# A three-layer feature-crossing network on one core: the head of the program reordered, layer 1's low weight parts formed from SBUF

## What was changed

- SP issues the copies of layer 0's weights to DRAM scratch before its half of the small tables, not after; the mirrored copy becomes a flat copy, whose rows are read with a stride.
- ACT issues the load of layer 1's weights before its half of the small tables.
- ACT writes only the high part of each bank of layer 1's weights, no second copy into a PSUM bank; VectorE takes the low part from the weights and the high part, both in SBUF.
- The small tables are grouped in triples whose ids are equally spaced where that can be; one-hot comparisons are made for all tables of one size at once, mask and product of a pick become one instruction for each table, and a pick's three reductions one instruction where the spacing is equal.
- VectorE makes the six picks after the low parts of banks 4 to 9, one after each, not before all of them.
- The high part of layer 0's weights (ACT) moves behind the cast of x0 and two of its rotations; their low part (VectorE) moves behind the first products.

```diff
@@ -33,7 +33,9 @@
+TRIPLES = ((2, 16, 30), (10, 13, 38), (21, 22, 23), (31, 33, 35), (5, 17, 29), (3, 14, 24))
...
@@ -127,10 +129,10 @@
-        small = sorted((f for f in range(F) if tables[f].shape[0] <= SMALL_ROWS * SMALL_PER), key=lambda f: tables[f].shape[0])
+        small = [f for triple in TRIPLES for f in triple]
-        assert all(tables[f].shape[0] == SMALL_ROWS * q for f, q in zip(small, per)) and len(small) % PICK == 0
-        assert all(len(set(per[k:k + PICK])) == 1 for k in range(0, len(small), PICK))
+        assert all(tables[f].shape[0] == SMALL_ROWS * q for f, q in zip(small, per)) and max(per) <= SMALL_PER
+        assert per == sorted(per) and all(len(set(per[k:k + PICK])) == 1 for k in range(0, len(small), PICK))
...
@@ -200,7 +202,9 @@
-        w0_twice = nc.dram_tensor("w0_twice", (2, F, 2 * F, M), FP32).ap()
+        w0_cols = nc.dram_tensor("w0_cols", (F, F + ROT - 1, M), FP32).ap()
+        w0_rows = nc.dram_tensor("w0_rows", ((F + ROT - 1) * F, M), FP32).ap()
...
@@ -278,7 +281,9 @@
-        PICK_STEPS = 2 + 2 * PICK
+        ONEHOT_STEPS = sum(1 if b - a == c - b else PICK for a, b, c in TRIPLES) + len(row_no) + 1
+        even = [c - b == b - a for a, b, c in TRIPLES]
+        pick_steps = [1 + PICK + (1 if e else PICK) for e in even]
...
@@ -377,20 +382,20 @@
         def _(sp):
             sp.dma_start(ids_all[:, 0, :], ids[0:P, :]).then_inc(ids0_in, 16)
             sp.dma_start(ident[:], c_ident).then_inc(ident_in, 16)
+
+            src = w0.rearrange("(f g) m -> f g m", g=F)
+            sp.dma_start(w0_cols[:, 0:F, :], src).then_inc(w0_in, 16)
+            sp.dma_start(w0_cols[:, F:F + ROT - 1, :], src[:, 0:ROT - 1, :]).then_inc(w0_in, 16)
+            for first, n in ((0, F), (F, ROT - 1)):
+                sp.dma_start(w0_rows[F * first:F * (first + n), :].rearrange("(p r) m -> p (r m)", p=F),
+                             w0[0:F * n, :].rearrange("(p r) m -> p (r m)", p=F)).then_inc(w0_in, 16)
             load_small(sp, range(0, n_small, 2))
-
-            for mirrored in range(2):
-                src = w0.rearrange("(g f) m -> f g m" if mirrored else "(f g) m -> f g m", g=F)
-                for first, n in ((0, F), (F, ROT - 1)):
-                    sp.dma_start(w0_twice[mirrored, :, first:first + n, :], src[:, 0:n, :]).then_inc(w0_in, 16)
             sp.wait_ge(w0_in, 16 * 4)
-            for mirrored, dst in ((0, va), (1, vb)):
+            for flat, row, step, dst in ((w0_cols.rearrange("f g m -> (f g) m"), F + ROT, 1, va), (w0_rows, F + 1, F, vb)):
                 for r in range(RPC):
                     n = len(range(r, ROT, RPC))
-
-                    flat = w0_twice[mirrored].rearrange("f g m -> (f g) m")
-                    rows = bass.AP(tensor=flat.tensor, offset=flat.offset + r * M,
-                                   ap=[[(2 * F + 1) * M, F], [RPC * M, n], [1, M]])
+                    rows = bass.AP(tensor=flat.tensor, offset=flat.offset + r * step * M,
+                                   ap=[[row * M, F], [RPC * step * M, n], [1, M]])
                     sp.dma_start(dst[F * r:F * (r + 1), 0:n, :], rows).then_inc(v_in, 16)
             sp.dma_start(ids_all[:, 1:GROUPS, :], ids[P:B, :].rearrange("(j p) f -> p j f", p=P)).then_inc(ids_in, 16)
             sp.wait_ge(zeroed, 3)
...
@@ -541,12 +546,11 @@
                 if 0 <= n - len(small_banks) < TURNS:
                     pe.wait_ge(onehot_copied, n - len(small_banks) + 1)
                 elif n >= len(small_banks):
-
-                    pe.wait_ge(pick_step, (n - len(small_banks) - TURNS) * PICK_STEPS + 2 + PICK)
+                    pe.wait_ge(pick_step, sum(pick_steps[:n - len(small_banks) - TURNS]) + 1 + PICK)
 
             def look_up():
 
-                pe.wait_ge(onehot_step, n_small + 2)
+                pe.wait_ge(onehot_step, ONEHOT_STEPS)
                 for n in range(TURNS):
                     bank_is_seen(n)
                     for k, i in enumerate(range(TURN * n, min(n_small, TURN * (n + 1)))):
...
@@ -719,8 +723,8 @@
 
         @block.scalar
         def _(act):
+            act.dma_start(w1_stage, w1.rearrange("(f g) m -> g f m", g=M)).then_inc(w1_in, 16)
             load_small(act, range(1, n_small, 2))
-            act.dma_start(w1_stage, w1.rearrange("(f g) m -> g f m", g=M)).then_inc(w1_in, 16)
 
             def permute(g, q):
 
...
@@ -798,13 +802,7 @@
             for u in range(BANKS):
                 fs = bank_features(u)
                 cols, n = slice(fs[0] * M, (fs[-1] + 1) * M), len(fs) * M
-                reach(act, w1_lo_ready, u - RING + 1)
                 act.activation(w1_hi[:, cols], w1_stage[:, cols], ACT.Copy).then_inc(w1_hi_ready, 1)
-                act.activation(u_ps[u % RING][:, 0:n].bitcast(F32R), w1_stage[:, cols], ACT.Copy).then_inc(w1_bank_ready, 1)
-            act.wait_ge(v_prep, CHUNKS + 2)
-            for c in range(CHUNKS):
-                last = act.activation(v_hi[0:rows_of(c), c, :], vs[0:rows_of(c), c, :], ACT.Copy)
-            last.then_inc(v_hi_ready, 1)
             permute(0, 0)
             act.wait_ge(w1_lo_ready, BANKS)
             act.wait_ge(xp_ready, 1)
...
@@ -812,6 +810,10 @@
                 rotate_x0(lambda out, x: act.activation(out, x, ACT.Copy), c).then_inc(xr_act, 1)
                 if c == XR_ACT[0]:
                     copy_xt(0)
+            act.wait_ge(v_prep, CHUNKS + 2)
+            for c in range(CHUNKS):
+                last = act.activation(v_hi[0:rows_of(c), c, :], vs[0:rows_of(c), c, :], ACT.Copy)
+            last.then_inc(v_hi_ready, 1)
             copy_xt(1)
             for c in XR_ACT[2:]:
                 rotate_x0(lambda out, x: act.activation(out, x, ACT.Copy), c).then_inc(xr_act, 1)
...
@@ -897,40 +899,53 @@
             dve.memset(dense_t[:], 0.0).then_inc(zeroed, 1)
             dve.memset(wt1_sb[:, 3, :], 0.0).then_inc(zeroed, 1)
             dve.wait_ge(ids0_in, 16)
-            dve.tensor_copy(ids_f, ids_all[:, 0, :]).then_inc(onehot_step, 1)
+            for n, (a, b, c) in enumerate(TRIPLES):
+                if even[n]:
+                    dve.tensor_copy(ids_f[:, PICK * n:PICK * (n + 1)], ids_all[:, 0, a:c + 1:b - a]).then_inc(onehot_step, 1)
+                else:
+                    for k, f in enumerate((a, b, c)):
+                        dve.tensor_copy(ids_f[:, PICK * n + k:PICK * n + k + 1], ids_all[:, 0, f:f + 1]).then_inc(onehot_step, 1)
             dve.wait_ge(counted, 2 * len(row_no) + 1)
-            dve.wait_ge(onehot_step, 1)
-            for i, f in enumerate(small):
-                dve.tensor_scalar(not_before[:, i, :], row_no[per[i]], ids_f[:, f:f + 1], None, ALU.is_le).then_inc(onehot_step, 1)
-            dve.wait_ge(onehot_step, n_small + 1)
+            dve.wait_ge(onehot_step, ONEHOT_STEPS - len(row_no) - 1)
+            for q in row_no:
+                i, n = per.index(q), per.count(q)
+                dve.tensor_tensor(not_before[:, i:i + n, :], row_no[q].unsqueeze(1).broadcast_to([P, n, SMALL_ROWS + 1]),
+                                  ids_f[:, i:i + n].unsqueeze(2).broadcast_to([P, n, SMALL_ROWS + 1]), ALU.is_le).then_inc(onehot_step, 1)
+            dve.wait_ge(onehot_step, ONEHOT_STEPS - 1)
             dve.tensor_tensor(onehot, not_before[:, :, 0:SMALL_ROWS], not_before[:, :, 1:SMALL_ROWS + 1],
                               ALU.subtract).then_inc(onehot_step, 1)
-            for n in range(PICKS):
+
+            def pick_rows(n):
+
                 q, w = per[PICK * n], widths[PICK * n]
                 bank = small_banks[(TURNS + n) % len(small_banks)][:, 0:PICK * w].rearrange("p (i w) -> p i w", w=w)
-                mask = q_mask[:, 0:PICK * q].rearrange("p (i q) -> p i q", q=q)
                 rows = picked_q[:, 0:PICK * q * D].rearrange("p (i q d) -> p i q d", q=q, d=D)
-                done = n * PICK_STEPS
+                done = sum(pick_steps[:n])
                 dve.wait_ge(block_ready, n + 1)
                 reach(dve, pick_step, done)
-                dve.tensor_copy(first_row, bank[:, :, w - 1]).then_inc(pick_step, 1)
+                dve.tensor_tensor(in_block, ids_f[:, PICK * n:PICK * (n + 1)], bank[:, :, w - 1], ALU.subtract).then_inc(pick_step, 1)
                 dve.wait_ge(pick_step, done + 1)
                 for k in range(PICK):
-                    f = small[PICK * n + k]
-                    dve.tensor_scalar(mask[:, k, :], q_no[:, 0:q], first_row[:, k:k + 1], ids_f[:, f:f + 1],
-                                      ALU.add, ALU.is_equal).then_inc(pick_step, 1)
+                    dve.scalar_tensor_tensor(rows[:, k], q_no[:, 0:q].unsqueeze(2).broadcast_to([P, q, D]), in_block[:, k:k + 1],
+                                             bank[:, k, 0:q * D].rearrange("p (q d) -> p q d", d=D),
+                                             ALU.is_equal, ALU.mult).then_inc(pick_step, 1)
                 dve.wait_ge(pick_step, done + 1 + PICK)
```

(38 more changed lines are left out.)

## The computation

```python
e = stack([tbl_f[ids[:, f]] for f in range(39)], axis=1)   # (1024, 39, 16), from 39 tables
x0 = xk = e
for W in (f0, f1, f2):                   # (39*39, 128), (128*39, 128), (128*39, 128)
    z = einsum('bfd,bgd->bfgd', x0, xk).reshape(b, f * g, d)
    xk = einsum('bpd,pm->bmd', z, W)
    outs.append(xk)
z = sum(concatenate(outs, axis=1), axis=-1)
h = concatenate([z, dense_ctx], axis=1)
h = maximum(h @ W_top1 + b_top1, 0)
h = maximum(h @ W_top2 + b_top2, 0)
y = h @ W_top3                           # (1024, 1)
```

## The kernel as it stood

| | before |
|---|---|
| median of 3 runs | 1316.27 us |
| the profiled execution's own time | 1316.82 us |
| its span in the profile | 1314.0 us |
| busy: TensorE, VectorE, GpSimd, ScalarE | 96%, 88%, 74%, 62% |
| granted TensorE clock, mean | 0.99 |
| chain that ended last | PE 82%, DVE 7%, POOL 4%, ACT 2%, issue 2% |

### Its profile

How to read it: one execution, slowest core, us unless ns; L and a number is a source line. 1 busy time by engine, 2 the same in 40 slices (tenths; PEclk the granted TensorE clock), 3 DMA queues, 4 the chain that set the end, 5 groups by cost and what they waited for, 6 DMA issues and landing times.

```text
span 1314.0 us, 22890 instructions
## 1 busy us (share of the span) xinstructions
PE 1260.3 (96%) x6027; PEld 1029.3 (78%) x6027; DVE 1160.9 (88%) x3682; ACT 816.3 (62%) x2502; POOL 975.9 (74%) x965
## 2 busy tenths in 40 slices
PE   3699999999999999999999999999999999999998
PEld 3466776788878888788887888878887888878886
DVE  7699999999889988999889998899989998899970
ACT  2567866675566755667556765667556675566543
POOL 7588788878788688877888788886878865465640
PEclk8799999999999999999999999999999999999999
DMA  6451232213221231213322132211312123120201
GB/s 197 117 152 38 56 83 63 54 23 87 57 58 44 45 88 40 59 30 70 70 48 59 24 85 62 56 50 30 91 43 61 37 57 79 39 55 24 36 1 17
DMA packets 107429, 78.30 MB, mean 60 GB/s; under 512 B 52337, under 2 KB 80145, under 8 KB 107221
## 3 DMA queue, kind: packets, MB, share of 16 engines
q1 hardware_dynamic: 95456, 71.18, 21.5%
q0 software_dynamic: 9408, 2.43, 2.1%
q10 hardware_dynamic: 2434, 3.23, 0.9%
HBM read 16.24 MB, written 4.94 MB: 16 GB/s over the span
## 4 chain that ended last, share of the span: by engine, by line
PE 82%; DVE 7%; POOL 4%; issue 2%; ACT 2%; DVEq 0%; POOLq 0%; ACTq 0%
PE u_ps L620 56%; PE x_ps L595 10%; PE post_ps L649 5%; PE post_ps L640 5%; DVE parts L975 4%; PE post_ps L659 2%; POOL parts L366 2%; PE post_ps L667 1%; DVE z_lo L859 1%; POOL xg L478 1%; DVE z_ps L868 1%; PE post_ps L536 1%; ACT parts L831 1%; DVE parts L971 1%; PE u_ps L640 1%
## 5 line engine op out<-in xcount | busy, mean ns | idle before, releaser
L975 DVE SCALAR_TENSOR_TENSOR parts<-u_ps,xp,parts 128x128 f32<-128x128 f32 x2816 | 779.8, 341 | 75.9 <-PE u_ps L620 69.4
L831 ACT ACTIVATE parts<-u_ps,xp 128x128 f32<-128x128 f32 x1920 | 551.9, 372 | 368.2 <-PE u_ps L620 364.6
L366 POOL TENSOR_TENSOR parts<-parts 128x1024 f32<-128x1024 f32 x508 | 621.3, 1223 | 195.5 <-ACT parts L831 107.6
L620 PE MATMUL u_ps<-w_hi,x_hi 128*128 128x512 f32 (+1 forms) x1280 | 557.2, 435 | 5.3 <-DVE parts L975 3.4
L620 PE MATMUL u_ps<-w_hi,x_lo 128*128 128x512 f32 (+1 forms) x1280 | 497.0, 388 | 0.0
L620 PE MATMUL u_ps<-w_lo,x_hi 128*128 128x512 f32 (+1 forms) x1280 | 495.7, 387 | 0.0
L478 POOL DMA_INDIRECT xg<-tbl,ids_all x294 | 282.3, 960 | 91.4 <-issue 61.7
L620 PEld LDWEIGHTS u_ps<-w_hi,x_hi 128*128 128x128 f32 x1280 | 241.8, 189 | 66.3 <-DVE parts L975 22.5
L620 PEld LDWEIGHTS u_ps<-w_hi,x_lo 128*128 128x128 f32 x1280 | 240.3, 188 | 49.2
L620 PEld LDWEIGHTS u_ps<-w_lo,x_hi 128*128 128x128 f32 x1280 | 242.5, 189 | 39.0
L760 ACT ACTIVATE z_hi<-z_ps 117x512 fp32r<-117x512 f32 (+1 forms) x217 | 131.0, 604 | 61.4 <-DVE z_ps L868 56.0
(11 more groups left out here) (106 smaller groups left out, 632.6 us busy)
## 6 DMA issues: line engine op xcount, KB each, us to landing
x_rot<-xt SPq DMA_DIRECT2D x620, 78.0 KB
x2r<-x SPq DMA_DIRECT2D x256, 32.0 KB
xg<-tbl,ids_all POOLq DMA_INDIRECT x294
x_rows<-xp SPq DMA_DIRECT2D x8, 320.0 KB, 4.2
blk<-x_rows SPq DMA_DIRECT2D x128, 20.0 KB
w_twice<-L_rec_f SPq DMA_DIRECT2D x2, 760.5 KB
wt_sb<-W_top SPq DMA_DIRECT2D x1, 768.0 KB, 5.6
w_twice<-L_rec_f SPq DMA_DIRECT2D x2, 370.5 KB
```

The lines of the kernel that those rows point to most:

```text
L366: eng.tensor_tensor(s[:, to:to + count], s[:, to:to + count], s[:, of:of + count], ALU.add).then_inc(add_step, 1)
L620: last = pe.matmul(out, x1[:, q % 2, r * P:(r + 1) * P], w[:, cols], start=(k == 0), stop=(k == 2))
L831: act.activation(parts[:, i % 2, features_of(True, i, u) + k, :], u_ps[s % RING][:, k * M:(k + 1) * M], ACT.Copy, scale=xp[:, j % 2, i, f: ...
L975: dve.scalar_tensor_tensor(acc, prod, x0, acc, ALU.mult, ALU.add).then_inc(dve_part, 1)
```

## Expected

The head was taken to bound the gain, through layer 1's weights and DVE's low parts and picks: cast of x0 at about 39 us instead of 43.0, 4 us off 1316.3, giving 1312.3 us, range 1307 to 1316.5.

## On the chip

Change in run time: +0.46%.

The kernel takes 1322.66 us (median of 6 runs, 1321.86 to 1323.22) against 1316.23 us before (6 runs): 1.0046 times, 95% interval 1.0033 to 1.0059. It is slower by 6.4 us; 1312.3 us was forecast.

A forecast was written before the change was run, and what follows sets the result against it.

The forecast's parts named there:

- their new place behind the weights: Head, DVE: the six picks move behind the weights' arrival, at an estimated 2.0 us per pick with merged operations.
- arrive at 19 to 20 us: Head, load of layer 1's weights: issued 5 us earlier with no tables ahead, estimated from the 28.68 us arrival before.
- about 19.5 us after the weights' arrival: Head, DVE's low parts and picks: 0.6 + 10 x 0.69 + 6 x 2.0 us.
- the sum: Head: weights' arrival at 19 to 20 us plus DVE's 19.5 us puts the cast of x0 at about 39 us.
- the 14.8 us between cast and layer 1: Head: transposes, rotations and layer 0's first quad keep their steps; layer 0's high and low parts fall into gaps.
- one for one: From layer 1's first matmul (57.80 us) DVE and TensorE run nearly full, so the head's 4 us gain reaches the end.
- The way to slower that was named: Head, shared DMA engines: weights arrive only at 26 us, picks end at 45.5, kernel about 1319 us; slower had chance 0.11.

## Review

### Why the prediction was wrong

The forecast was 1312.3 us, 4 us faster than before; the kernel became 6.4 us slower. The main cause: the change issues the 2.5 MB load of layer 1's weights ahead of ScalarE's nine table loads, and ScalarE's program then stood in the issue of these tables until 24.24 us, 22.5 us for nine issues that took 4.67 us before. The first of them alone took 13.20 us. Only after that could it copy the one-hot vectors (25.57 us instead of 11.16) and round the weights. The picks (VectorE's selection of the looked-up rows), which need the one-hot copies, ended at 46.47 us instead of 31.42, and all that waits for them moved. With the nine tables issued by SP and nothing else changed back, the picks ended at 37.66 us and the kernel took 1314.07 us, 8.6 us less than with the change. So the hold accounts for 8.8 of the picks' 15 us; the other 6.2 go with their new place behind the weights, which the prediction had reckoned with. With that one line moved in the kernel before, and nothing else of the change, it took 1323.5 us, 7.5 us more than before.

- The prediction had the weights, issued 5 us earlier and with no tables ahead, arrive at 19 to 20 us. This was right: they landed near 18.7 us, and with the tables on SP their rounding began at 18.87.
- It gave VectorE about 19.5 us after the weights' arrival, for the low parts and the picks. The length was right, 18.0 us measured. The step that failed is the start: the sum took arrival as the moment of use. The rounding began at 27.75 us, because the engine that rounds was also the engine that issued. So the cast of x0 came at 46.57 us, not at 39; before, it came at 43.02. With the tables on SP it came at 37.77, and the forecast would have been near (1312.3 against 1314.07 us), but partly by luck: of the 5.2 us gained at the cast, only 1.6 were left at layer 1's start, by the next step, and 2.6 at GpSimd's first sum, by the one after it.
- It kept the 14.8 us between cast and layer 1 as they were. This failed too: the stretch became 18.8 us. VectorE's rotations, 1.45 us behind the cast's start before, came 4.12 us behind it, since the sums of layer 0's weights (seven adds) now stood between; these took 3.83 us instead of 1.50 beside GpSimd's casts. With GpSimd's casts held back they took 1.49 us. The other 1.4 us of the 4.0 fell between rotations and layer 1, where TensorE's first products took longer: two of them 1.91 us, where later ones of the same shape took 1.02. The granted clock was 0.50 (1.2 GHz) up to 57 us, after a stretch in which TensorE was hardly busy (0.29 us from 44 to 48), and 1.00 (2.4 GHz) from 58 on; in the kernel before it had risen by 49 us. With the tables on SP, though, the two took 1.91 us at a recorded 1.00, so the recorded clock does not account for all of it.
- It let what the head saves or loses at layer 1's start reach the end one for one. This was incomplete. A second line runs from the last pick and the casts through GpSimd's 21 gathers, some 26 us, to its first sum, which VectorE waits for two tiles on. When layer 1 was brought forward by 4.4 us and this line put back by 1.8 us, by holding GpSimd's casts back, the kernel became 3.4 us slower. In the changed kernel that first sum is 6.55 us later than before, and the span 6.5 us longer; layer 1's start is 7.6 us later. With the picks put ahead of the low parts it was the other way round: the casts came 4.2 us earlier, layer 1 started 1.05 us later, GpSimd's first sum waited 1.01 us for VectorE, and the time stayed within 1 us.
- The way to slower that was named, weights arriving at 26 us behind shared transfers, was not what happened to the changed kernel. With ScalarE's tables put back ahead of the weights, and layer 0's copies still early, the weights did arrive late, at 32.9 us instead of 28.7, and the kernel took 1329.27 us; but there too it was the issue that came late (11.61 us instead of 5.73, since the nine tables took 10.55 us to issue), while issue to landing took 21.3 us instead of 22.9. So ScalarE's old order alone does not win the time back.
- The low parts from SBUF and the merged picks were not tried one by one. VectorE's line was shorter by 1.5 us than the estimate, so they are not seen as a cause of the loss.

What remains open: of the 3.4 us that casting later cost, 1.7 show in GpSimd's sums up to the last, and some 1.5 in TensorE's last stretch, where the granted clock fell to 0.50 in the profiled execution. Why it fell is not shown: TensorE had been busy for 2.65 of the 4 us before, as in the changed kernel, where it stayed at 1.00. What makes an issue long is not shown either, only when it was.

### What to carry to other kernels

Issuing a DMA takes time of the engine that issues it: here a small load behind a large one held ScalarE's program for 13.20 us, and nine of them for 22.5 us, so keep such issues on an engine with nothing else due, and read the issue's length in the timeline. Before an arrival is moved forward, see what the first user of the data is doing at that time. And where two lines leave the same point, check both: speeding one (layer 1's start) at the cost of the other (GpSimd's gathers) made the kernel slower.

### What the hardware showed that was not expected

The length of an issue varied with what had been issued before it. One 80 KB table took 0.5 us to issue at the head of ScalarE's queue (nine in 4.67 us) and 13.20 us behind a 2.5 MB load. It grew beside another engine's load as well: in the kernel before with ScalarE's 2.5 MB load moved first, SP's nine table issues, with nothing new ahead of them on SP, took 13.49 us instead of 7.49. The Trainium skill's page "DMA: Bandwidth & Descriptors", section "Issuing engines are not separate DMA queues", says that initiating a DMA takes sequencer time that is usually small beside the DMA itself; here the measurement decides otherwise, as one table's issue took 13.20 us and the whole 2.5 MB load ahead of it landed 17.9 us after its own issue. The same section says that DMAs of all issuing engines run on the same 16 DMA engines and interleave; the run with ScalarE's order put back agrees, in which nine table issues took 10.55 us beside SP's earlier copies instead of 4.67.

VectorE's seven adds of two SBUF tensors took 1.50 us alone and 3.83 us beside GpSimd's three casts. The casts took 3.05 us there, and 2.99 and 3.02 us with the adds moved away, so nearly all of the loss was VectorE's. The Trainium skill's page "SBUF — State Buffer", section "SBUF: two separate sides", says that VectorE with two SBUF inputs and a GpSimd operation that reads SBUF exclude each other on a shared port pair for a whole instruction; the trace agrees: moving either of the two away brought the adds back to 1.49 or 1.50 us. With the picks first, the casts met the ten low parts, also with two SBUF inputs, and both were longer: 4.04 us for the casts, 8.30 us for the ten low parts, of which five had taken 3.10 in the changed kernel with no casts beside them.
